# Weighing the attention values two steps behind their transposed scores

## What was changed

TensorE weighs the values of step s - 2, from step 2 on, behind the first transposed and the first plain product of step s, where before it weighed those of step s - 1 at the end of step s. In the last step it weighs step 13 behind the first transposed product and step 14 behind the fourth (before: behind the third). ScalarE makes the copy attT behind the third exponential of a step with kb 1, where it made it behind the first.

```diff
@@ ScalarE
                         if i == 1 and kb == 2 and g + 1 < NG:
                             max_high(g + 1)
-                        if i == 0 and kb == 1 and g >= 1:
+                        if i == 2 and kb == 1 and g >= 1:
                             wait("pv_done", NT * g)
                             act.activation(attT[:, :], bank[6], ACT.Copy).then_inc(S["attT_made"], 1)
@@ TensorE
                     for i in range(GH):
                         scoresT_block(s, i)
                         more_scores(1)
-                        if s > LAST and i == 2:
+                        if s > 1 and i == 0:
+                            weigh_values(s - 2)
+                        if s > LAST and i == 3:
                             weigh_values(s - 1)
                         between(s, i)
                     if kb == 1 and g >= 1:
                         turn_out(g - 1)
-                    if 0 < s <= LAST:
-                        weigh_values(s - 1)
                 weigh_values(STEPS - 1)
```

## The computation

```python
q, k, v = (qkv[:, :, 0], qkv[:, :, 1], qkv[:, :, 2])
scores = jnp.einsum('bnhd,bmhd->bhnm', q, k) / jnp.sqrt(jnp.float32(HEAD_DIM))
attn = jax.nn.softmax(scores, axis=-1)
out = jnp.einsum('bhnm,bmhd->bnhd', attn, v).reshape(b, n, EMBED)
return jnp.einsum('bne,fe->bnf', out, out_w) + out_b
```

## The kernel as it stood

| | us |
|---|---|
| median of 3 runs | 560.58 |
| lowest, highest | 558.88, 560.76 |
| the profiled execution, its own time | 560.99 |
| its span in the trace | 559.2 |
| TensorE matmul busy | 487.9 (87%) |
| VectorE busy | 338.9 (61%) |
| ScalarE busy | 260.8 (47%) |
| TensorE on the chain of work that ended last | 64% |

### One profiled run, no edit

How to read it: one execution, slowest core, us unless ns; L and a number is a source line. 1 busy time by engine, 2 the same in 40 slices (tenths; PEclk the granted TensorE clock), 3 DMA queues, 4 the chain that set the end, 5 groups by cost and what they waited for, 6 DMA issues and landing times.

```text
span 559.2 us, 7922 instructions
## 1 busy us (share of the span) xinstructions
PE 487.9 (87%) x2584; PEld 333.9 (60%) x2584; DVE 338.9 (61%) x708; ACT 260.8 (47%) x473; POOL 72.8 (13%) x86
## 2 busy tenths in 40 slices
PE   4837499999989899999989899999899899996895
PEld 2725265565769674565768664565679554543684
DVE  2484397764652788864652798764742896723423
ACT  1601145665434346665434346665434225684341
POOL 3873000001110320001110410001200500000200
PEclk9968597999989989999999999999989858999798
DMA  8305610300170140300180132100360222100001
GB/s 224 143 1 69 85 18 20 41 2 1 39 94 2 39 57 19 40 1 0 37 95 0 55 40 41 18 1 5 54 73 0 68 27 41 19 3 1 0 1 38
DMA packets 14835, 21.11 MB, mean 38 GB/s; under 512 B 3168, under 2 KB 7136, under 8 KB 14816
## 3 DMA queue, kind: packets, MB, share of 16 engines
q1 hardware_dynamic: 14816, 20.87, 21.6%
HBM read 5.92 MB, written 2.10 MB: 14 GB/s over the span
## 4 chain that ended last, share of the span: by engine, by line
PE 64%; DVE 16%; DMA 6%; ACT 4%; SPq 4%; issue 4%; POOL 1%; DVEq 1%; ACTq 0%
PE bank L1009 10%; PE bank L962 10%; PE bank L1213 9%; PE bank L1022 8%; PE bank L1185 7%; PE bank L857 6%; DMA q_stack<-qk_l 5%; DVE row_max L650 3%; PE bank L873 2%; SPq L258 2%; PE bank L933 1%; ACT probs L476 1%; SPq L263 1%; PE bank L891 1%; PE bank L1167 1%
## 5 line engine op out<-in xcount | busy, mean ns | idle before, releaser
L650 DVE TENSOR_REDUCE row_max<-bank 128x1 f32<-128x512 f32 x256 | 160.5, 681 | 32.0 <-PE bank L962 32.0
L476 ACT ACTIVATE probs<-bank 128x512 f32<-128x512 f32 x256 | 138.4, 600 | 80.7 <-PE bank L1009 80.5
L962 PE MATMUL bank<-k_stack,q_stack 80*128 80x512 f32 x256 | 114.5, 477 | 18.3 <-DVE qk_l L634 7.6
L1009 PE MATMUL bank<-q_stack,k_stack 98*128 98x512 f32 x256 | 103.4, 441 | 0.6 <-DVE tokT_l L574 0.5
L1009 PEld LDWEIGHTS bank<-q_stack,k_stack 98*128 98x128 f32 x256 | 48.1, 197 | 61.5 <-ACT probs L476 31.4
L962 PEld LDWEIGHTS bank<-k_stack,q_stack 80*128 80x128 f32 x256 | 53.6, 214 | 46.4 <-DVE row_max L650 23.9
L1022 PE MATMUL bank<-probs,v_ext 128*32 128x512 f32 x512 | 69.9, 619 | 3.3 <-ACT probs L476 3.3
L814 DVE TENSOR_TENSOR hot<-probs,hot 128x512 fp32r<-128x512 f32 x32 | 22.2, 693 | 59.5 <-ACT hot L514 59.5
L354 POOL TENSOR_TENSOR rstd<-var_eps,minus_half 128x2 f32<-128x2 f32 (+1 forms) x12 | 11.3, 942 | 329.0 <-DVE var_eps L601 329.0
L1213 PE MATMUL bank<-w_h,hot 128*128 128x272 f32 x256 | 52.8, 291 | 1.1 <-DVE hot L814 1.0
L1213 PEld LDWEIGHTS bank<-w_h,hot 128*128 128x128 f32 x256 | 41.8, 188 | 4.2 <-issue 3.5
(11 more groups left out here) (173 smaller groups left out, 739.6 us busy)
## 6 DMA issues: line engine op xcount, KB each, us to landing
k_stack<-qk_h SPq DMA_DIRECT2D x32, 128.0 KB, 4.2
q_stack<-qk_h SPq DMA_DIRECT2D x32, 128.0 KB, 5.1
k_stack<-qk_l SPq DMA_DIRECT2D x16, 128.0 KB, 3.8
q_stack<-qk_l SPq DMA_DIRECT2D x16, 128.0 KB, 5.3
out_dram<-h SPq DMA_DIRECT2D x16, 128.0 KB, 1.7
probs<-in_idx_dram SPq DMA_DIRECT2D x5, 256.0 KB, 3.3
probs<-in_wqkvT_dram SPq DMA_DIRECT2D x1, 768.0 KB, 6.6
probs<-in_w2T_dram SPq DMA_DIRECT2D x1, 768.0 KB, 9.2
```

What stands on the lines that cost most here:

```text
L476: act.activation(probs_ring[:, s % PROBS, i, :], bank[scoresT_bank(n)], ACT.Exp, scale=float(HD) ** -0.5).then_inc(S["exped"], 1)
L650: dve.reduce_max(row_max[:, g % 2, at:at + 1], bank[max_bank(n)], axis=AX.X)\
L962: pe.matmul(bank[max_bank(n)], q_stack[0:80, g % SLOTS, at + P * i:at + P * (i + 1)], k_stack[0:80, g % SLOTS, at:at + T], start=True, sto ...
L1009: pe.matmul(bank[scoresT_bank(n)], k_stack[0:STK, g % SLOTS, T * i + P * kb:T * i + P * (kb + 1)], q_stack[0:STK, g % SLOTS, T * i:T * (i ...
```

## On the chip

The edit cost 2.5% of the run time.

The changed kernel takes 573.96 us (median of 4 runs, 572.0 to 575.89) against 560.02 us before (median of 4): ratio 1.0246, 95% interval 1.0214 to 1.0277. It is slower by 13.9 us, nearly twice the 7.6 us of the forecast sum, and lies above the forecast range, which ended at 571.0 us. The four runs fall into two pairs, near 572.0 and near 575.9 us. The traced execution is the slowest, 575.89 us, with a span of 574.2 us (before: 559.2 us).

What follows compares the result with a forecast made beforehand. The prediction took TensorE to limit the attention loop, with the other engines waiting for it. Losses of 0.99 and 0.9 us in each of four sequences made 7.6 us: 567.8 us predicted, range 563.5 to 571.0.

Steps and rivals of the forecast that it cites:

- the forecast sum: Attention loop, four sequences: 4 x (0.99 + 0.9) = 7.6 us lost, of which a little may be hidden.
- Steady steps, nothing expected: Steps of 3.07 us from weighing to weighing: values weighed had their probabilities ready, so TensorE is freed from no wait.
- The way to a faster kernel that the prediction named: Gaps around each of 64 weighings shrink by 0.08 us: 5 us won, 555.5 us; faster by over 0.5%: chance 0.07.
- The weighing behind product 48, 0.99 us a sequence: Fourth group's first score product waits for its DMA rows, cannot start sooner; a weighing comes behind it: 0.99 us lost.
- The stall ahead of the transposes, 0.9 us: Transposes at L1033 wait for the late copy attT, about 0.9 us twice a sequence; the first covered, the second counts.
- ScalarE might hide some of it late in the last sequence: Where ScalarE sets the pace late in the last sequence, a little of the loss may be hidden; no size given.

## Looking back

### Why the prediction was too low

**Main cause.** The change costs time because it opens two gaps on TensorE, which sets the pace of the attention loop. The weighing of step 4 now comes behind score product 48, the first plain product of the fourth group of heads, and no longer fills the wait for that product's rows; and the copy attT, moved behind the third exponential, is late for the transposes that read it. With the weighing of step 4 put back ahead of product 48 and the copy put back behind the first exponential, the kernel took 561.3 us, 0.33% above the time before, although the other weighings kept their new places. With the copy alone put back it took 567.6 us, with the weighing alone 567.1 us, against 573.96 us with neither. Behind the wait for product 48, with or without the gap of the copy ahead of it, TensorE's clock also fell to about half in some sequences, so that the loop lost more than its waits.

**Steady steps, nothing expected: right.** From weighing to weighing such a step takes 3.05 us, 3.07 before. Where the weighing stands in it makes next to no difference. The way to a faster kernel that the prediction named, 0.08 us won around each of 64 weighings, gave 0.02 us in such a step.

**The weighing behind product 48, 0.99 us a sequence: right in kind, somewhat low.** The prediction had product 48 start at a fixed distance from an earlier product, with a weighing fewer between them. The distance from the last transposed product of step 3, which allows the transfer, is 9.05 us (225.87 to 234.92), 9.04 before (220.75 to 229.79). From step 2 to step 6 the trace has 1.19 us more where the clock stayed up: the weighing, 0.99 us, and 0.2 us that no experiment took apart.

**The stall ahead of the transposes, 0.9 us, in steps 5 and 9 of each sequence, with that of step 9 alone counted: right in kind, a little high.** The transposes of a finished group's output wait for ScalarE's copy attT. The trace shows 0.49 to 0.57 us of idle TensorE. Putting the copy back saves 0.72 us from step 6 to step 10 (13.27 to 12.55). The stall of step 5 is indeed covered by the wait for product 48: with the copy late and all weighings in their old place the stretch from step 2 to step 6 grew by 0.2 us only. That ScalarE might hide some of it late in the last sequence had the wrong sign: there the stall of step 13 is 1.20 us (0.48 before), and the end costs 1.25 us.

**Waits for the row maxima: left out.** They cost 0.2 to 0.3 us a sequence ahead of the first product of step 8, with another 0.4 us in the first sequence of both traces of the changed kernel. A weighing fewer lies between the transpose of the maxima and that product: 5.20 us lay between them before (230.58 to 235.78), and 4.36 us with both places put back (230.63 to 234.99), 0.84 us less although a weighing of 0.99 us is gone. Against them stands a gain that was left out as well, 0.45 us in each of three sequences from step 10 to the last weighing.

**The step that failed** is the sum, 4 x (0.99 + 0.9) = 7.6 us, which charges idle time of TensorE at its own length and takes everything behind it to run at full speed. Without falls of the clock the loop comes to 4 x (1.19 + 0.90) + 1.25 - 3 x 0.45 = 8.3 us, close to the forecast. But behind waits of 0.57 and 0.68 us (with the copy put back, behind one of 1.44 us) the granted clock of the next stretch was 0.54 (0.55), that is mostly 1.2 of 2.4 GHz: the weighing took 1.71 instead of 0.99 us. In the traced run two falls cost 2.4 us up to step 6 and 0.8 us behind it, 3.2 us together. With 0.4 us for the maxima of the first sequence the loop took 11.9 us more than before; in a second trace of the same kernel, which had one fall, it took 10.1 us more.

The Trainium skill, TensorE: Matmul & The Clock Gate, section "What's actually happening", has the clock at two levels, chosen by how busy the engine has been. Its thin-matmul example under "HAM oscillation — how this bites in real kernels" has the same order of events: TensorE waits for a transfer and the next work starts at half clock. The trace agrees on the two levels and on the order. The example's waits are 3 to 5 us long; here 1.25 us in two pieces, or 1.4 us in one, came ahead of a fall, and the same waits in other sequences did not.

**What stays open.** The falls explain only a part of what the sum missed. Of the 15.0 us by which the traced span grew, 11.9 lie in the loop from step 2 on, and 0.4 in its first two steps. Another 1.4 us stand at the start, before the transpose of the first row maxima (78.35 against 76.99). That is chance: the kernel with the copy early showed 76.98 in one trace and 79.44 in the other. Nearly all of the last 1.3 us lies between the third and the fourth loop, where the clock was down for longer than before:

```profile
407.30:412.00 4.70, 4.70 (x22) 3.46 (x20) 2.16 (x3) 0.59 (x1) 0.00 (x0) 0.64 1.08 119
418.00:423.40 5.40, 5.40 (x19) 4.02 (x19) 2.30 (x4) 0.59 (x1) 0.00 (x0) 0.51 1.09 118
```

The first row is the kernel before, with a granted clock of 0.64, the second the changed one, with 0.51 over a longer stretch. In every kernel the clock is down for stretches outside the loop, and not at the same places; there the eight traces need between 371.6 and 377.2 us (before: 374.1), and two traces of one kernel differ by 4.5 us. So the excess of 13.9 us between the medians can't be divided exactly. The two untraced runs of 572.0 us had a granted clock of 0.929 over the span, no lower than the 0.920 to 0.929 of the kernel before. That speaks for waits as most of their loss, but how they divide isn't known. With the copy alone moved late, and no fall in step 6, the median rose by 9.2 us, of which the loop of its trace shows 4.7. Nor was it shown what decides, behind equal waits, whether the clock falls.

### What to carry to other kernels

When work is moved past an instruction that waits for a transfer, count what now lies between the transfer's trigger and its reader: work taken out of that stretch comes back as a wait of its length, even where the steady step shows nothing. The same holds for a copy moved down in the order of its engine's work: check each reader of it that did not move. And where such gaps come on TensorE, look at the granted clock behind them: here each fall cost as much again as the waits ahead of it. Read it from windows of the stretch and not from the busy time of the whole span. That had grown by 7.2 us in the first trace of the changed kernel, but with the copy put back it was 487.8 us with two falls in step 6 (before: 487.9), and with the one weighing put back 491.7 us with none.

### What the runs showed of the hardware

The prediction did not reckon with a fall of TensorE's clock behind waits as short as these. In the two traces of the changed kernel, with waits of about 0.57 and 0.63 to 0.75 us shortly after one another, the clock fell behind them in three of eight sequences; in the two traces with one wait of 1.4 to 1.5 us for the score product, in four of eight. In the traces of the kernel before, of the late copy alone, of the one weighing put back and of both edits, where such a wait was missing or single and under 0.7 us, it fell at that place in none of sixteen. Length alone does not decide it: late in the last sequence a single wait for the copy of 1.19 to 1.45 us, in the four traces with the copy late, was followed by no fall. A fall cost between 1.15 and 1.55 us in the stretch of some 14 us that holds it (15.84 to 16.20 us against 14.65 to 14.70), and up to 0.4 us more in the next, up to step 10. Equal waits in one and the same execution were followed by a fall in one sequence and not in the next.
